# Causal attention: the mask of the transposed scores moves from TensorE products to a GpSimd select on the exponentials

## The diff under test

The transposed score is written without its mask. GpSimd gets a new step, `mask`: once the exponential of a tile is there, a select over its diagonal blocks (2 x 2 x 128 elements a partition in two tiles of a group, 2 x 4 x 128 in the third) keeps the allowed ones and writes 0.0 over the rest, in place. `mix` waits for the selects instead of the exponentials, and `mix`, `mturn` and `divide` come two slots later. In GpSimd's list a tile's select stands in the slot of its exponential, ahead of that slot's other steps.

```diff
--- before.py
+++ after.py
@@ -1598,7 +1598,6 @@
         cos = sb("cos", [P, TPB, ROT])
         sin = sb("sin", [P, TPB, ROT])
         causal = sb("causal", [P, P], BF16)
-        causalT = sb("causalT", [P, P], BF16)
         sqs = sb("sqs", [P, TPB, E])
         ss = sb("ss", [P, TPB])
         rs = sb("rs", [P, TPB])
@@ -1655,6 +1654,7 @@
         valued = sem("valued")
         tscored = sem("tscored")
         expd = sem("expd")
+        masked = sem("masked")
         mixed = sem("mixed")
         mcopied = sem("mcopied")
         mturned = sem("mturned")
@@ -1677,7 +1677,7 @@
         SQUARE, VAR, XN, QUANT, ITURN, PROJECT, ROTATE, VALUE = 0, 0, 2, (4, 6), 7, 8, (9, 10, 12), 11
         SPLIT, TURNS = (14, 18), (17, 19, 19, 20, 21, 22)
         SCORE, MSPLIT, QTURNS, TSCORE = 24, 47, (49, 50, 51, 52), 55
-        MIX, MTURN, DIVIDE = 60, 62, 64
+        MIX, MTURN, DIVIDE = 62, 64, 66
         OQUANT, OTURN, OUT, ADD = (84, 85), 87, 88, 90
 
         def due(turn, m, at):
@@ -1703,7 +1703,6 @@
 
         @block.gpsimd
         def _(pool):
-            pool.memset(causalT[:], 0.0)
             pool.memset(causal[:], 0.0)
             pool.memset(kp[:], 0.0)
             for i in range(2):
@@ -1715,8 +1714,6 @@
 
             pool.affine_select(out=causal[:], in_=causal[:], compare_op=ALU.is_ge, fill=NEG, base=0,
                                pattern=[[-1, P]], channel_multiplier=1)
-            pool.affine_select(out=causalT[:], in_=causalT[:], compare_op=ALU.is_ge, fill=NEG, base=0,
-                               pattern=[[1, P]], channel_multiplier=-1)
             for i in range(3):
                 pool.memset(val[i][:, :, :, AD:AD + 1], 1.0)
 
@@ -1737,7 +1734,17 @@
                         ins = pool.tensor_copy(qp[s % 2][:, :, :, AD * dst:AD * (dst + 1)], qp[s % 2][:, :, :, AD * src:AD * (src + 1)])
                 ins.then_inc(doubled, 1)
 
+            def mask(s, d):
+                n, j = divmod(d, GD)
+                pool.wait_ge(expd, s * ND + d + 1)
+                own = ex[n % 2][:, j].rearrange("p q (i t) -> p q i t", t=S if j < 2 else P)[:, :, :, 0:P]
+                pool.affine_select(out=own, in_=own, compare_op=ALU.is_ge, fill=0.0, base=0,
+                                   pattern=[[0, 2], [0, own.shape[2]], [1, P]], channel_multiplier=-1).then_inc(masked, 1)
+
             for turn, m in slots():
+                for d in range(ND):
+                    if (s := due(turn, m, TSCORE + 2 * d)) is not None:
+                        mask(s, d)
                 if (s := due(turn, m, VAR)) is not None:
                     root(s)
                 for part in range(2):
@@ -1825,24 +1832,20 @@
                     view = ps[:].rearrange("p q (i t) -> p q i t", i=2)
                     for par in range(2):
                         lo = 64 * par
-                        pe.matmul(view[:, par], kT[s % 3][lo:lo + 64, kv, 0:P], qmT[s % 2][lo:lo + 64, 2 * kv:2 * kv + 2, :],
-                                  start=True, stop=False, skip_group_check=True)
+                        mm = pe.matmul(view[:, par], kT[s % 3][lo:lo + 64, kv, 0:P], qmT[s % 2][lo:lo + 64, 2 * kv:2 * kv + 2, :],
+                                       start=True, stop=True, skip_group_check=True)
                 else:
                     view = ps[:].rearrange("p q (i t) -> p q i t", i=4)
                     for jj in range(2):
                         kv = 2 * n + jj
                         for par in range(2):
                             lo = 64 * par
-                            pe.matmul(view[:, par, 2 * jj:2 * jj + 2, :], kT[s % 3][lo:lo + 64, kv, P:S],
-                                      qmT[s % 2][lo:lo + 64, 2 * kv:2 * kv + 2, P:S], start=(jj == 0), stop=False, skip_group_check=True)
-                for par in range(2):
-                    own = view[:, par, :, 0:P]
-                    mm = pe.matmul(own, r.identb[:], causalT[:, None, :].to_broadcast([P, own.shape[1], P]),
-                                   start=False, stop=True, skip_group_check=True)
+                            mm = pe.matmul(view[:, par, 2 * jj:2 * jj + 2, :], kT[s % 3][lo:lo + 64, kv, P:S],
+                                           qmT[s % 2][lo:lo + 64, 2 * kv:2 * kv + 2, P:S], start=(jj == 0), stop=(jj == 1), skip_group_check=True)
                 mm.then_inc(tscored, 1)
 
             def mix(s, n):
-                pe.wait_ge(expd, s * ND + (n + 1) * GD)
+                pe.wait_ge(masked, s * ND + (n + 1) * GD)
                 pe.wait_ge(valued, s + 1)
                 after(pe, mcopied, s * NGRP + n)
                 for j in range(2):
```

## The computation

```python
qkv = bit_linear(x_norm, w_qkv)
...
q = apply_rotary(q, cos, sin)
k = apply_rotary(k, cos, sin)
qg = q.reshape(b, NKV, G, s, HD)
scores = jnp.einsum('bkgsd,bktd->bkgst', qg, k) / np.sqrt(HD).astype(np.float32)
causal = jnp.tril(jnp.ones((s, s), dtype=bool))
scores = jnp.where(causal[None, None, None, :, :], scores, -jnp.inf)
attn = jax.nn.softmax(scores, axis=-1)
out = jnp.einsum('bkgst,bktd->bkgsd', attn, v)
...
return bit_linear(out, w_out)
```

## The kernel as it stood

| what | value |
|---|---|
| median of three runs (lowest, highest) | 2984.29 us (2976.93, 2985.83) |
| the profiled execution's own time | 2980.28 us |
| its span | 2978.4 us |
| busy: TensorE, weight loads, VectorE, ScalarE, GpSimd | 82%, 52%, 64%, 53%, 31% |
| transposed score tiles, first to last matmul (trace) | 1829.7 us to 2153.9 us |
| from 1980 to 2020 us: TensorE, VectorE, ScalarE, GpSimd busy | 31.9, 30.3, 25.0, 3.9 us |
| granted TensorE clock there, in parts of full speed | 0.93 |

### Profiler output for the unedited kernel

One profiled execution on the slowest core, in us unless ns is written; L12 is line 12 of the kernel. 1 busy time (PEld: TensorE's weight loads), 2 busy tenths in 40 slices (PEclk: granted clock), 3 DMA queues, 4 the chain that ended last, 5 costly groups with the idle time before them and its releaser, 6 DMA issues. The chain is left out here.

```text
span 2978.4 us, 43222 instructions
## 1 busy us (share of the span) xinstructions
PE 2450.9 (82%) x12758; PEld 1539.7 (52%) x12759; DVE 1896.4 (64%) x4036; ACT 1592.4 (53%) x3562; POOL 933.1 (31%) x799
## 2 busy tenths in 40 slices
PE   7899999889999994777777946788759749699995
PEld 3466666555666663444444533333246514466663
DVE  6788888778888886888883146777353442233333
ACT  4677777567777771888891114566415310132222
POOL 2354454344444442000000020000031127455554
PEclk9999999999999997666667967998869868799997
DMA  3112121103122202900001000000010024598886
GB/s 107 55 32 65 42 52 43 40 8 65 43 50 64 43 15 89 346 2 2 1 1 34 0 20 1 1 1 1 1 25 1 2 85 161 162 206 190 197 196 153
DMA packets 129039, 193.69 MB, mean 65 GB/s; under 512 B 17888, under 2 KB 89312, under 8 KB 127840
## 3 DMA queue, kind: packets, MB, share of 16 engines
q1 hardware_dynamic: 84960, 135.34, 16.2%
q0 software_dynamic: 23616, 33.24, 5.9%
q10 hardware_dynamic: 20288, 22.94, 2.9%
HBM read 123.56 MB, written 67.91 MB: 64 GB/s over the span
## 5 line engine op out<-in xcount | busy, mean ns | idle before, releaser
L635 POOL TENSOR_TENSOR h_mix<-h_decay,cb 128x768 f32<-128x768 f32 x128 | 250.5, 1957 | 378.1 <-ACT h_decay L723 378.1
L2911 POOL DMA_INDIRECT moe_sums<-ex_y,ex_sidx x132 | 205.7, 1558 | 188.7 <-DVE ex_y L3108 69.6
L754 ACT ACTIVATE h_xt<-h_pxt,h_sel 128x128 f32<-128x128 f32 x512 | 146.4, 368 | 146.7 <-PE h_pxt L691 146.7
L1304 ACT ACTIVATE xq_ex<-xq_ps,xq_nmax,xq_qs 128x512 f32<-128x512 f32 x256 | 205.2, 844 | 2.7 <-DVE xq_nmax L1360 2.7
L2974 PE MATMUL ex_pg<-ex_w,ex_xT 128*128 x528 | 189.6, 482 | 13.0 <-DVE ex_row L3096 10.1
L284 DVE SCALAR_TENSOR_TENSOR h_pre<-h_px,first_par,h_pre 128x510 f32<-128x510 f32 (+2 forms) x192 | 143.1, 746 | 56.6 <-ACT h_pre L742 47.0
L3031 ACT ACTIVATE ex_gate<-ex_pg 128x176 f32<-128x176 f32 x132 | 41.9, 318 | 253.0 <-DVE ex_row L3096 240.3
L723 ACT ACTIVATE h_decay<-h_decay,h_less 128x128 f32<-128x128 f32 x512 | 176.7, 399 | 0.0
L284 DVE SCALAR_TENSOR_TENSOR h_pre<-h_px,h_par,h_pre 128x510 f32<-128x510 f32 (+2 forms) x192 | 143.1, 745 | 52.1 <-ACT h_pre L742 42.2
L1357 DVE TENSOR_REDUCE xq_top<-xq_ps 128x2 f32<-128x1024 f32 x128 | 156.4, 1222 | 17.2 <-PE xq_ps L1226 13.7
L2071 DVE TENSOR_REDUCE at_nmax<-at_pd 128x4 f32<-128x1024 f32 (+1 forms) x96 | 117.3, 1222 | 75.3 <-PE at_pd L1801 73.3
(11 more groups left out here) (418 smaller groups left out, 6149.5 us busy)
## 6 DMA issues: line engine op xcount, KB each, us to landing
moe_tiles<-blank SPq DMA_DIRECT2D x4, 6804.0 KB, 43.9
ex_w<-moe_w SPq DMA_DIRECT2D x64, 352.0 KB
ex_xg<-moe_tiles ACTq DMA_DIRECT2D x138, 162.0 KB, 3.3
first_cumb<-cum_rows SPq DMA_DIRECT2D x16, 1024.0 KB, 8.3
h_cumb<-cum_rows SPq DMA_DIRECT2D x16, 1024.0 KB, 8.9
ex_wd<-moe_wd SPq DMA_DIRECT2D x64, 176.0 KB
first_w<-w_xg SPq DMA_DIRECT2D x4, 1024.0 KB, 8.4
h_w<-w_xg SPq DMA_DIRECT2D x4, 1024.0 KB, 11.7
```

The lines of the kernel that those rows point to most:

```text
L635: pool.tensor_tensor(mix[j % 2][:], decay[j][:], cbj, ALU.mult).then_inc(matched, 1)
L754: ins = act.activation(xt[j % 2][:, t, :], pxt[:, t, :], ACT.Copy, scale=sel[s.vb][:, t, 0, j:j + 1])
L1304: ins = act.activation(ex[(s * ND + d) % 3][:, par, :], ps[d % 2][:, par, :], ACT.Exp, bias=nmax[s % 2][:, at:at + 1], scale=qs[s % 2][:, ...
L2911: pool.indirect_dma_start(out=r.sums[i % 2][:, :], out_offset=bass.IndirectOffsetOnAxis(ap=sidx[i][:, 0:1], axis=0), in_=y[i][:], in_offse ...
```

## Timing with the edit

New time over old: 1.0083, so slower.

The changed kernel takes 3007.25 us (median of 11 runs, 2994.16 to 3020.66), the kernel before beside it 2983.23 us (median of 11). The ratio is 1.0083, with a 95% interval of 1.0067 to 1.0100: a loss of under 1%, but clear of the noise. The profiled execution took 3007.02 us with a span of 3005.2 us.

The account below looks back on a forecast made before the run. The prediction took no single engine as the bound: TensorE is busiest but runs in program order and waits for the others. 2984 - 22 + 8 + 5 = 2975 us, 8 times in 10 between 2953 and 3000.

Parts of the forecast that it names:

- 60% of 38 us of TensorE's time in the mask products is won, 22 us: On TensorE in the causal attention stage: the removed mask products take 38 us at most, 60% counted as gain, 22 us.
- GpSimd's copies come later, 5 us: On GpSimd: once a sequence a narrow select stands ahead of its copies for the transposes, 8 x 0.62 = 5 us lost.
- a mix waits 0.25 us longer for its select, 8 us in all: On TensorE ahead of the mixes: each of 32 mixes waits 0.25 us for its group's wide select, 8 us lost.
- The narrow select's price: On GpSimd: a select of 512 elements takes 0.62 to 1.30 us, bounded by a copy and a two-input operation.
- the wide one: On GpSimd: a select of 1024 elements takes 1.24 to 2.61 us.
- The prediction's own account of how it could end on the other side: Mixes wait 51 us in all and copies come 10 us later, against 38 us removed: about 3007 us; slower had chance 0.29.
- upper prices: On GpSimd: the top of the bounds for the selects, 1.30 us for 512 elements and 2.61 us for 1024.

## Afterwards

### Why the prediction was wrong

The prediction was 2975 us, from 22 us won on TensorE, 8 us lost in front of the mixes and 5 us in front of the transposes; the kernel took 3007.25 us, 24 us more than before.

The main cause is a term that the sum put at nothing: the two-slot move of the mixes (the products of the exponentials with the values), with their turning back and the divide. The prediction priced the products and the selects, and treated the move as what gives the selects time. But TensorE went through its list in order, and a mix used to stand just ahead of two groups of transposes that wait for VectorE, and filled these waits. Moved behind them, it left TensorE idle: in one turn a mix started at 2003.74 us though its selects had ended by 1996.18 us, and TensorE had stood still for 4.68 us in between. In four steady turns, in which the pipeline of sequences is full, the waits for the residual add went from 3.7 to 18.0 us and those for the rounded activations from 2.3 to 10.0 us. The kernel before with nothing but this move took 2996.90 us, 0.58% (17 us) more. Its four turns grew by 22.2 us, where the whole change grew them by 27.1 us; its drain, the end of the stage in which no new sequence enters, was 11.4 us shorter. With the mix put one slot earlier, again ahead of these transposes, the changed kernel took 2992.47 us, 0.36% more than before for the 0.83% of the whole change. So of the 0.83% the move alone makes 0.58%, the selects behind it add 0.51%, and the products taken out, run alone, give back 0.25%. What part the divide's new place has in this no run separates.

Leaving the move out does not save the change, however. With the selects kept and the three steps back in their old slots the kernel took 3005.02 us, as much above the kernel before (0.82%): there the selects add 1.07% to the removal alone, and the mixes wait 42.4 us for selects over the stage. So the selects' latency was paid in either place, in waits of the mixes or in waits of the transposes, and in none of the three placements that were run did the kernel get faster than before.

The step "60% of 38 us of TensorE's time in the mask products is won, 22 us" was too large (60% of 38 us is 23 us, which changes little). The products removed alone, with no select and no move, gave 7 us (2974.52 for 2981.71 us beside it). TensorE's busy time in four turns fell by 13.7 us there, but its waits grew by 18.1 us; 12.9 us of that were waits for VectorE, which was busy for 126.85 of the 176.96 us of these turns. The scores' waits for its row maxima grew most, from 3.5 to 10.1 us. What shortened was the drain (89.97 for 97.15 us). With the move made, too, the turns won nothing: they took 195.02 us with the products and 196.20 us without. In the full change even the busy time hardly fell (137.89 for 140.20 us), as the granted clock went from 0.90 to 0.79.

The step "GpSimd's copies come later, 5 us" did not happen. The waits of the transposes for them were 25.2 us before and 24.2 us after, since no select held GpSimd up when their input came: in the whole stage it stood idle for 77.2 us just ahead of these copies.

The step "a mix waits 0.25 us longer for its select, 8 us in all" named the right mechanism in the wrong place and size. The narrow select's price was bounded rightly (646 ns within 0.62 to 1.30 us), the wide one came out below its bounds (1098 ns, under 1.24 us), and TensorE waited only 5.0 us for selects in the whole stage. Yet without its selects the changed kernel took 2985.52 us, 0.32% above the kernel before beside it for 0.83%, so they cost 0.5% (15 us). In the profiles most of that lies in the drain, 94.82 us with selects and 82.66 us without: in its last three groups of heads little other work fills the gap, and TensorE's clock is 0.57, where it is 1.00 without selects. The sum had no term for the drain.

The prediction's own account of how it could end on the other side named 3007 us and hit the time by luck. It had the selects at their upper prices and every mix waiting 1.6 us for them; neither was so (1098 ns for the wide select, 5.0 us of waits in the whole stage).

TensorE's granted clock over the four steady turns, in one profiled execution each, was 0.90 before, 0.87 with the move alone, 0.86 with the removal alone, 0.80 with both and 0.79 with selects too; these are means over two levels, 1.2 and 2.4 GHz. Behind the idle stretch of 4.68 us 16 transposes took 1.87 us, behind one of 1.38 us before they took 1.05 us. That longer waits lower the clock is argued from this, not shown, as no run changed the clock by itself, and the two do not go strictly together: with the mix one slot earlier the waits were 48.0 us and the clock 0.81, with the removal alone 50.6 us and 0.86. The Trainium skill, "TensorE: Matmul & The Clock Gate", Part 1, describes a gate with these two levels that follows how busy the engine has been. The trace agrees in direction: 1057 ns is the median of the first mix matmuls in the changed kernel, 617 ns before.

### What to carry to other kernels

When an instruction moves in the list of an in-order engine, look at what stands on either side of its old place: an instruction ahead of a waiting one is the filler of that wait, and its removal can cost as much of the wait as it covered. Price a move by itself, as a change of its own, even if it comes with one that seems to be the point, and try more than one place: here one slot less won back more than half of the loss. Cut a pipelined stage into steady turns and drain before summing, since a latency that other sequences hide in the turns stands bare in the drain.

### What the runs showed of the hardware

A GpSimd select of 512 f32 elements a partition took 646 ns and one of 1024 took 1098 ns. Worked out from these two, that is 0.88 ns an element and about 0.19 us fixed, an estimate, and far from the two-input operation of 768 elements in 1956 ns, or 2.5 ns an element. The Trainium skill, "GPSIMD Engine Reference", section 3.1, gives 769 ns for 512 elements as measured in its best case, a tight unrolled loop without data-dependent branching; here the select is quicker.

While selects run, some VectorE operations take longer. VectorE groups before, 1770 to 2200 us:

```profile
...
L1571 DVE TENSOR_SCALAR at_xn<-at_xn,at_inv 128x256 f32<-128x256 f32 x14 | 4.3, 350 | 0.7
...
```

and changed, 1770 to 2230 us:

```profile
...
L1571 DVE TENSOR_SCALAR at_xn<-at_xn,at_inv 128x256 f32<-128x256 f32 x14 | 6.6, 512 | 0.7
...
```

The scaling of the activations went from 350 to 512 ns and the rotation, with two SBUF inputs, from 484 to 536 ns (means of 14 and 8). The changed kernel without its selects has 350 and 484 ns again, so the selects are the cause. These and similar groups make a few microseconds in the stage. The Trainium skill, "GPSIMD Engine Reference", section 1, says that GpSimd shares its SBUF interfaces with VectorE and contends with VectorE's instructions that have two SBUF inputs or run in a two-port mode. The trace agrees for the rotation; in which mode the scaling runs no row shows.
